# Three waits of an eight-stage transformer kernel moved: stack clears between running sums, a weight turn ahead of a residual, weight loads issued earlier

**Profile.** One profiled execution on the slowest core, in us unless ns is written; L12 is line 12 of the kernel. 1 busy time (PEld: TensorE's weight loads), 2 busy tenths in 40 slices (PEclk: granted clock), 3 DMA queues, 4 the chain that ended last, 5 costly groups with the idle time before them and its releaser, 6 DMA issues. The chain is left out here.

```text
span 1683.7 us, 20881 instructions
## 1 busy us (share of the span) xinstructions
PE 1532.6 (91%) x7643; PEld 1080.8 (64%) x7643; DVE 1014.5 (60%) x1911; ACT 674.0 (40%) x1300; POOL 341.6 (20%) x250
## 2 busy tenths in 40 slices
PE   7999999999999658998996899899698999989998
PEld 5788888877767423576885355455584555556887
DVE  6777777712323689346445789898345777744444
ACT  1355555501121230301322599896251555533221
POOL 3100000001303100104005069497641000000000
PEclk9999999999899779989998989899899999999999
DMA  5200000042322300014552013121001343101212
GB/s 185 72 14 19 13 19 13 7 125 67 118 75 67 115 1 0 1 50 139 193 179 65 27 63 100 50 101 63 16 1 23 74 104 91 23 1 46 62 58 63
DMA packets 93905, 105.26 MB, mean 63 GB/s; under 512 B 13909, under 2 KB 77513, under 8 KB 93694
## 3 DMA queue, kind: packets, MB, share of 16 engines
q1 hardware_dynamic: 90750, 95.86, 19.0%
q0 software_dynamic: 3072, 8.30, 1.6%
HBM read 83.39 MB, written 14.55 MB: 58 GB/s over the span
## 5 line engine op out<-in xcount | busy, mean ns | idle before, releaser
L989 POOL TENSOR_TENSOR m_state_c<-m_state,m_c 128x1024 f32<-128x1024 f32 x64 | 153.4, 2399 | 86.9 <-DVE m_state L2870 71.2
L2870 DVE TENSOR_TENSOR_SCAN m_state<-m_decay,psum 128x512 f32<-128x512 f32 x128 | 148.9, 1207 | 14.2 <-POOL m_state_c L989 9.4
L3018 DVE TENSOR_REDUCE a_max_pieces<-psum 128x4 f32<-128x512 f32 (+2 forms) x176 | 107.8, 639 | 51.7 <-PE psum L1740 29.8
L2227 ACT ACTIVATE a_probT<-psum 128x512 f32<-128x512 f32 (+1 forms) x176 | 97.3, 558 | 89.4 <-PE psum L1767 85.9
L1608 PE MATMUL psum<-m_state_c,ident 128*128 128x512 f32 x256 | 121.0, 596 | 3.8 <-POOL m_state_c L989 3.8
L936 POOL TENSOR_TENSOR rstd<-var_eps,half_neg 128x4 f32<-128x4 f32 x18 | 20.4, 1131 | 431.5 <-DVE var_eps L2313 431.3
L2578 DVE TENSOR_TENSOR f_h<-f_silu,psum 128x512 f32<-128x512 f32 (+1 forms) x46 | 31.4, 685 | 108.1 <-ACT f_silu L1981 94.4
L1088 PE MATMUL psum<-ones_bf,ident_bf 128*128 128x512 bf16 x311 | 80.4, 416 | 16.8 <-ACT m_t L2059 4.6
L1981 ACT ACTIVATE f_silu<-psum 128x512 f32<-128x512 f32 (+1 forms) x46 | 27.5, 597 | 166.5 <-PE psum L1271 132.5
L2158 ACT ACTIVATE m_b_inputT<-m_dtuT,m_bcT 128x256 f32<-128x256 f32 x218 | 93.1, 496 | 0.7 <-PE psum L1600 0.6
L1600 PEld LDWEIGHTS psum<-ident,m_b_inputT 128*128 128x128 f32 x512 | 62.0, 151 | 42.8 <-DVE m_state L2870 35.3
(11 more groups left out here) (457 smaller groups left out, 3539.8 us busy)
## 6 DMA issues: line engine op xcount, KB each, us to landing
f_fc<-in_L_ffn_fc_w_dram SPq DMA_DIRECT2D x16, 1024.0 KB, 5.8
m_c<-m_c_rows SPq DMA_DIRECT2D x32, 512.0 KB, 3.6
f_share<-f_share_rows SPq DMA_DIRECT2D x32, 256.0 KB, 3.3
f_out_rows<-f_out SPq DMA_DIRECT2D x15, 256.0 KB, 2.2
f_slot_rows<-f_out SPq DMA_DIRECT2D x1, 2560.0 KB, 9.6
f_rows_in<-f_slot_rows SPq DMA_DIRECT2D x10, 256.0 KB, 3.0
wkv<-in_L_attn_Wk_dram SPq DMA_DIRECT2D x16, 128.0 KB, 2.2
wkv<-in_L_attn_Wv_dram SPq DMA_DIRECT2D x16, 128.0 KB, 2.2
```

The lines of the kernel that those rows point to most:

```text
L989: pool.tensor_tensor(hc2[c][:], h2[c][:], c_wide[v][:].rearrange("p (b s) -> p b s", b=BATCH), ALU.mult).then_inc(s_hc, 1)
L2227: act.activation(probT3[n % 2][:, PROB3[i]:PROB3[i] + wide], bank[TURNED3[at % 3]][:, 0:wide], ACT.Exp).then_inc(s_exp3, 1)
L2870: ins = dve.tensor_tensor_scan(h2[c][:, b], dec2[c][:, b], bank[4 + 2 * c + b], 0.0, ALU.mult, ALU.add)
L3018: dve.tensor_reduce(max_of3[n % 2][:, int(diagonal), t_, heads[0]:heads[-1] + 1], o, AX.X, ALU.max).then_inc(s_max3, 1)
```

**Starting point.**

| | us |
|---|---|
| median of 3 runs | 1678.1 (1677.97 to 1679.89) |
| the profiled execution, its own time | 1685.69 |
| its span, first to last instruction | 1683.7 |
| PE busy, mean granted clock | 1532.6, 0.953 |
| DVE, ACT, POOL busy | 1014.5, 674.0, 341.6 |

**Task.**

```python
x = x + A0(layernorm(x))      # 16-head attention
x = x + F0(layernorm(x))      # 8 routed experts (top 2) + a shared MLP of width 704
x = x + M1(layernorm(x))      # RWKV block: time mix, then channel mix, own layer norms
x = x + F1(layernorm(x))      # 8 routed experts (top 2), width 1024
x = x + M2(layernorm(x))      # Mamba block, state 16
x = x + F2(layernorm(x))      # ternary weights: h = silu(gate) * up; rms_norm(h) @ Wproj
x = x + A3(layernorm(x))      # grouped attention, 32 query heads, 8 key heads
x = x + F3(layernorm(x))      # 16 experts
```

**Change tried.**

1. `clear_stacks` becomes `clear_stack(i)`, i = 0 to 11. POOL does i = 0 to 5 (the four pairs of memsets and two selects) ahead of the sums, and i = 6 to 11 (the other six selects) one at a time behind the sums of units 1, 3, 5, 7, 9, 11.
2. In `recurrence1` PE no longer waits for F0's residual adds before it turns the small vectors and M1's weights. The 13 jobs rotate over banks 4, 5, 6, since 0 to 3 still hold F0's sums.
3. SP issues the load of `in_raw` behind the store of e = 2 and those of `out_raw`, `xp_raw`, `A_raw`, `conv_w` behind the store of e = 4.

```diff
@@ sync
-                elif e == 5:
+                elif e == 2:
                     sp.dma_start(in_raw[:], rows("L2_attn_in_proj_w")).then_inc(s_w1, 16)
+                elif e == 4:
                     sp.dma_start(out_raw[:], rows("L2_attn_out_proj_w")).then_inc(s_w1, 16)
...
@@ gpsimd
             def sum_squares():
 
-                pool.wait_ge(s_o5_mm, 4)
+                for i in range(STACKS3 + 2):
+                    clear_stack(i)
                 ch.step(pool.memset(sumsq[:], 0.0))
...
                         pool.tensor_tensor(o, o, sq6[n % 2][:], ALU.add).then_inc(s_ssq, 1)
+                        if n % 2 and STACKS3 + 2 + n // 2 < 3 * STACKS3:
+                            pool.wait_ge(s_ssq, n + 1)
+                            clear_stack(STACKS3 + 2 + n // 2)
...
+            def clear_stack(i):
+
+                c, u = i // STACKS3 - 1, i % STACKS3
+                if c < 0:
                     ch.step(pool.memset(k_stack3[u][:].bitcast(F32), 0.0))
                     ch.step(pool.memset(q_stack3[u][:].bitcast(F32), 0.0))
...
+                else:
                     ch.sync()
+                    rows = k_stack3[u][96:128]
+                    ins = pool.affine_select(rows, rows.bitcast(F32), pattern=[[-1, REP3], [0, SEQ]], base=-REP3 * c,
+                                             channel_multiplier=1, compare_op=ALU.not_equal, fill=-1.0)
+                    if c == 0:
+                        ch.step(ins)
+                        ch.sync()
+                    else:
+                        ins.then_inc(s_clear3, 1)
+                        pool.wait_ge(s_clear3, u + 1)
...
@@ tensor
-            def turn_weights(jobs):
+            def turn_weights(jobs, banks):
 
                 for dst, blocks in jobs:
                     n = wt.next()
-                    if n >= 4:
-                        pe.wait_ge(s_wt, n - 3)
+                    if n >= len(banks):
+                        pe.wait_ge(s_wt, n - len(banks) + 1)
...
             def recurrence1():
                 pe.wait_ge(s_rows_b, 16 * len(ROWS_B))
-                pe.wait_ge(s_res, ADDED["f0"])
                 pe.transpose(bank[7][:, 0:40], rows_b[:], ident[0:40, 0:40]).then_inc(s_cols_mm, 1)
                 pe.wait_ge(s_w1, LOADED["m1"])
-                turn_weights(turns1)
+                turn_weights(turns1, BANKS_T1)
                 pe.wait_ge(s_wt, len(turns1))
```

More of the change, by code:

```diff
@@ L361, in build @@
         LOADED = {"m1": 16 * 7, "m2": 16 * 12, "a3": 16 * 16, "f3_router": 16 * 18}
+        BANKS_T1, BANKS_T = (4, 5, 6), (0, 1, 4, 5)
         s_wt_mm = sem("weights_turned")
@@ L993, in spread_and_states @@
                     states(pool, half, state)
-            def clear_stacks():
-                pool.wait_ge(s_o5_mm, 4)
-                pool.wait_ge(s_norm, TT * 9)
-                for u in range(STACKS3):
+            def clear_stack(i):
+                c, u = i // STACKS3 - 1, i % STACKS3
+                if c < 0:
                     ch.step(pool.memset(k_stack3[u][:].bitcast(F32), 0.0))
                     ch.step(pool.memset(q_stack3[u][:].bitcast(F32), 0.0))
-                ch.sync()
-                for c in range(2):
-                    for u in range(STACKS3):
-                        rows = k_stack3[u][96:128]
-                        ins = pool.affine_select(rows, rows.bitcast(F32), pattern=[[-1, REP3], [0, SEQ]], base=-REP3 * c,
-                                                 channel_multiplier=1, compare_op=ALU.not_equal, fill=-1.0)
-                        if c == 0:
-                            ch.step(ins)
-                        else:
-                            ins.then_inc(s_clear3, 1)
-                    ch.sync()
-                pool.wait_ge(s_clear3, STACKS3)
+                else:
+                    ch.sync()
+                    rows = k_stack3[u][96:128]
[7 more added lines that the diff above has]
+                        pool.wait_ge(s_clear3, u + 1)
             def clear_v():
@@ L1055, in _ @@
                 if n == 8:
-                    clear_stacks()
+                    pool.wait_ge(s_o5_mm, 4)
+                    pool.wait_ge(s_norm, TT * 9)
                     sum_squares()
@@ L1367, in _ @@
             wt = Count()
-            def turn_weights(jobs):
+            def turn_weights(jobs, banks):
                 for dst, blocks in jobs:
                     n = wt.next()
-                    if n >= 4:
-                        pe.wait_ge(s_wt, n - 3)
+                    if n >= len(banks):
+                        pe.wait_ge(s_wt, n - len(banks) + 1)
                     for c, src in enumerate(blocks):
-                        o = bank[(0, 1, 4, 5)[n % 4]][:, c * P:(c + 1) * P]
+                        o = bank[banks[n % len(banks)]][:, c * P:(c + 1) * P]
                         if src.dtype == BF16:
@@ L1541, in state_space2 @@
                 pe.wait_ge(s_w1, LOADED["m2"])
-                turn_weights(turns2)
+                turn_weights(turns2, BANKS_T)
                 pe.wait_ge(s_res, ADDED["f1"])
@@ L1658, in ternary2 @@
                 pe.wait_ge(s_res, ADDED["m2"])
-                turn_weights(turns6)
+                turn_weights(turns6, BANKS_T)
                 pe.wait_ge(s_wt, len(turns1) + len(turns2) + len(turns6))
@@ L2035, in _, with copy_turned @@
             wt = Count()
-            def copy_turned(jobs):
+            def copy_turned(jobs, banks):
                 for dst, blocks in jobs:
@@ L2040, in copy_turned @@
                     act.wait_ge(s_wt_mm, n + 1)
-                    src = bank[(0, 1, 4, 5)[n % 4]]
+                    src = bank[banks[n % len(banks)]]
                     act.copy(dst, src.rearrange("p (a c) -> p a c", a=dst.shape[1]) if len(dst.shape) == 3 else src).then_inc(s_wt, 1)
@@ L2051, in recurrence1 @@
             def recurrence1():
-                copy_turned(turns1)
+                copy_turned(turns1, BANKS_T1)
                 act.wait_ge(s_cols, 2)
@@ L2118, in state_space2 @@
             def state_space2():
-                copy_turned(turns2)
+                copy_turned(turns2, BANKS_T)
                 act.wait_ge(s_w1, LOADED["m2"])
@@ L2243, in ternary2 @@
             def ternary2():
-                copy_turned(turns6)
+                copy_turned(turns6, BANKS_T)
                 for b in range(BATCH):
```

**Predicted.** It took PE's idle time in three places as the bound: F2 (waiting on POOL's selects), M1's start (F0's residual), M2's start (late takes). -10.0 - 6.5 - 1.4 = -17.9 off 1678.1 gave 1660.2 us, range 1653 to 1668.

**After the run.** The edit saved 1.1% of the run time.

| | before | changed |
|---|---|---|
| median, us | 1678.24 (1677.97 to 1679.89, 4 runs) | 1660.26 (1657.05 to 1660.70, 4 runs) |
| ratio | | 0.9887, 95% interval 0.9870 to 0.9904 |
| the profiled execution, its span | 1685.69, 1683.7 | 1660.14, 1658.4 |
| mean granted clock | 0.953 | 0.962 |

The kernel is 18.0 us faster by the medians (19.0 by the ratio), against a forecast of 17.9. The waits for POOL in F2 and for the residual ahead of M1's turns are gone, and the takes start earlier. That the sum came out almost exactly is luck: one term was too large, one too small, and changes that I hadn't counted stand beside them.

What follows compares the result with a forecast made beforehand.

Steps and rivals of the forecast that it cites:

- The pause in F2, -13.0: F2: with two selects ahead of the sums PE doesn't stop, and unit 5's gate/up begins 13.0 us sooner.
- The selects between the sums, +3.0: F2: six selects between the sums delay `f_h_lo`, taken as 0.5 us each, +3.0, with ends 0 and 9.8.
- the worst case: F2: `f_h_lo` stands for the whole of a select, 1.6 us each, 9.8 for six; as a rival 1667.0 us, chance 0.10.
- F2 in all, -10.0: F2: the pause's -13.0 and the selects' +3.0 together, -10.0 us.
- M1's turns, -6.5: M1's start: turns follow F0's last product, dummies aren't held, turns of `m_normalised` end at 570.4 instead of 576.87; -6.5 us.
- Rival (3): M1: turns give 2.0 us less, by clock staying at 0.50 or later DVE; 1662.2 us, chance 0.10 together with (5).
- M2's loads, -1.4: M2's start: earlier loads let the last store land sooner; only DVE's idle 1.37 us comes back, -1.4 us.
- -4 as an end: M2's start: the gain of the loads might reach -4 us if PE's products follow.
- The fear that earlier takes delay ACT's activations, +5: F1: takes 3 us sooner fall beside ACT's last activations, bound +5 us; as a rival 1666.6 us, chance 0.07.
- The sum: Whole kernel: -10.0 - 6.5 - 1.4 = -17.9 us, taken off the median 1678.1 to give 1660.2 us.
- (4): F2: selects make PE pause, bringing its clock to 0.50 for most of F2; +13, 1691 us, chance 0.03.
- (5): M1: F0's or M1's weights come last, so turns start later, PE idles 2 us more; 1662 us, chance 0.10 with Rival (3).

Runs made afterwards that it cites:

- memsets_between: Changed kernel with POOL's clears split otherwise: two stacks cleared whole ahead of F2's sums, two memset pairs and four selects between; 1660.35 us in one run.
- only_turns: Kernel before with PE's change in M1 alone (turns at once behind F0's last product, banks 4, 5, 6); 1672.95 us, ratio 0.9972.
- only_sums: Kernel before with the change on POOL alone (two selects ahead of F2's sums, six between them); 1669.76 us, ratio 0.9942.
- filled_twice: Changed kernel with halved selects in F2, 16 dummies in M1, and 22 and 20 dummies on PE at M2's start; 1653.56 us, ratio 0.9851.
- half_selects: Changed kernel with each of the six selects between F2's sums cut into two, one behind each of sums 0 to 11; 1656.02 us, ratio 0.9876.

**Why the prediction was right, point by point.**

The forecast, 1660.2, and the result, 1660.26, agree more closely than the steps behind them. The mechanisms of F2 and M1 were right; that errors in the terms cancelled was luck.

- **The pause in F2, -13.0.** Right. From the first gate/up product of F2 to that of unit 5 it took 29.21 us before and 17.16 after, 12.05 less, with one of the six selects (0.64) inside, so 12.7. `f_h_hi` of unit 2 waits for DVE only, and the clock is 1.00 behind it.
- **The selects between the sums, +3.0.** Right in mechanism, 0.41 each measured against 0.5 taken, 2.4 in all. What I had as the worst case, that an `f_h_lo` beside a select is held to its end, was what happened each time. The cost stayed low since only 0.95 to 1.01 us of a select were left when `f_h_lo` came, and 0.53 to 0.58 every second time, and since PE's slack took 0.38 of it. The trace of before showed this too, and I read it wrongly: the selects beside the `f_h_lo` of 1.39 and 1.04 us ended at 1206.17 and 1208.49, and each `f_h_lo` 0.55 us behind its select. That neither reached 2 us said only how late in the select it had come. The Trainium skill, page "SBUF — State Buffer", section "Who interferes with whom", says that a DVE instruction with two SBUF inputs contends with a GpSimd instruction that reads SBUF, not with one that only writes it. The traces agree: `f_h_lo` ends 0.54 and 0.55 us behind a select that began first (runs 1196.81 to 1198.36, 1207.68 to 1209.36), a half select beside an `f_h_lo` that began first takes 1.35 (half of a whole one is 0.96), a memset doesn't count, and `f_h`, with one input in PSUM, stays at 0.67 to 0.69.
- **F2 in all, -10.0.** Measured -10.3 against its own trace. Not in the sum: +1.6 for the 16 products on the squares, at half clock. It showed in three of the four traces with whole selects between the sums at 3.6 us, in the fourth (`memsets_between`) at 2.84, and in none of the traces with halved selects. Why the clock falls there was not tried by itself. In six of the seven kernels with selects between the sums (all but `memsets_between`) F3's router products gave about as much back. Before, then in the changed kernel:

```profile
1515.23 5.11 PE L1846 MATMUL psum<-xnT,f_router 128*16 128x512 f32 x8 [2.47 <-ACT xnT L1988]
```

```profile
1491.98 3.59 PE L1850 MATMUL psum<-xnT,f_router 128*16 128x512 f32 x8 [2.47 <-ACT xnT L1992]
```

They take 3.59 us in all six, and 4.94 to 5.28 in the other six traces, where a stretch at clock 0.50 falls on them (before: 1514.90 to 1518.32). So the last column of the table is 417.4 to 417.7 for these six and 418.2 to 419.3 for the others. Both the loss and the gift are the clock's, and neither was in the forecast.

- **M1's turns, -6.5.** This step was wrong in size: -5.3, and -5.2 to -5.6 against the other traces with the old turns. The turns went as laid out, faster even, as PE was at full clock from the first job. The error is in "the first of them ask for `xn` tiles that DVE writes from 563.37 on, so they are not held". They were held, for 4.86 us, since DVE's chain, not the turns, was late; and PE paid for the pause with 1.3 us of half clock in the dummies. The profiled execution of before hid this. Its late activations in F0 had brought the end of F0 close to the end of DVE's chain (10.1 us ahead of `m_normalised`, where it is 13.3 to 13.5 in the other traces), and I took 5.32 us of PE idle time for the normal case, where it is 8.5 to 8.6. Rival (3), DVE later than the turns, at 2.0 us was near to that.
- **M2's loads, -1.4.** The first half of the mechanism is right: the 1 MB held the last store, and the first take comes 2.9 us behind it. The term itself rests on a misreading and is wrong in size. DVE's 1.37 us stand before the add of a product sum, which PE had finished at 904.60, and end with "remote" at 911.45, 0.06 us before ACT's late copy: they belong to that delay, and no take was waited for. What takes cost DVE is 0.64 and 0.81 us, in `only_turns` and `only_sums`. The stretch lost 3.7 us against before and 3.2 to 3.3 against these two, since PE's clock came back 6 to 7 us earlier in the traces with an early load (in `filled_twice` it didn't fall). I had -4 as an end "if PE's products follow", but no clock in the working of it. By the times the part alone is worth less, 1.2 and 1.8 us, with intervals of 1.6 to 1.8 us to each side. The fear that earlier takes delay ACT's activations, +5, didn't come true in any trace.
- **The sum.** -10.3 - 5.3 - 3.7 + 1.6 is -17.6 (from the unrounded terms), and -2.2 in the stretches between, of which 1.7 stand in the last one (1.5 of them F3's router products). So the errors, -0.3, +1.2, -2.3 and +1.6, cancelled in the stages. To take 17.9 off the median, not the profiled execution's 1685.69, gave the right level: 4.1 of its 7.6 us over the median are the late activations. But that the places had "local causes that don't depend on it" was not so: M1's 5.32 and M2's 1.37 us both were shaped by its late engines. By their ratios the three parts timed alone take off 9.7, 4.7 and 1.2 us, 15.6 together, against 19.0 for all; the intervals, 1.6 to 2.9 us to each side, don't tell these apart. The lower end of the range, 1653, doesn't follow from what is named for it either: 1660.2 - 3.0 - 1.1 is 1656.1.
- **The rivals.** (4), half clock through F2, was decided against by the clock 1.00 in both stretches of 14 us; (5) by the first small turn, which begins at 547.39, while F0's last product is still ending (547.56).

**What to carry to other kernels.**

When an engine is to be filled with work that was queued behind a wait, find out which chain the wait stood for: PE's idle time before it (5.3 or 8.6 us) says nothing of the gain, the distance between the end of the other chain and the end of this one (10.5 us, floor 3.8) says it. A pause that moves can cost PE again, as half clock behind it (1.3 to 1.4 us in M1), so where a clock row shows 0.50 behind it, try products that wait for nothing; look first at what comes next, since in M2 the copies took most of the gain. Read a wait whose end the profile puts down to "remote" in a second execution before building on it. And on POOL beside DVE, look at who reads what: cut the reading instructions short, or put the writing ones into that place (2.2 and 0.9 us in F2).

**What the runs showed of the hardware that was not expected.**

- ACT woke late four times in the trace of before, each time beside POOL's indirect DMAs: by 3.2 us at 455.59, by 2.6 and 5.8 us at 544.74 and 551.15, which together cost that execution 4.1 us, and by 6.4 us for M2's copies at 911.51. At the last one DVE woke late too, at 911.45. In the other eleven traces none of this happened, with the same DMAs in the same places. What delays them stays open.
- PE's granted clock moves whole stages by 1 to 2 us with no edit in them: the same 19 dummies behind the same pause of 4.8 us took 5.59, 5.57 and 7.00 us in `changed`, `only_turns` and `half_selects`, and F3's eight router products 3.59 or 4.94 to 5.28.
- In M2 the work came 0.6 to 0.8 us earlier, the clock rose 6 to 7 us earlier and the stretch was another 2.6 us shorter, in eight traces against three.
